# Expert stage: the decoded code is biased by VectorE from PSUM, without a copy by ScalarE

**Profiler page.** One profiled execution on the slowest core, in us unless ns is written; L12 is line 12 of the kernel. 1 busy time (PEld: TensorE's weight loads), 2 busy tenths in 40 slices (PEclk: granted clock), 3 DMA queues, 4 the chain that ended last, 5 costly groups with the idle time before them and its releaser, 6 DMA issues.

```text
span 1398.2 us, 34230 instructions
## 1 busy us (share of the span) xinstructions
PE 1236.3 (88%) x12232; PEld 622.2 (44%) x12232; DVE 1099.5 (79%) x3359; ACT 1093.8 (78%) x2708; POOL 1007.3 (72%) x724
## 2 busy tenths in 40 slices
PE   3943799999999999858999999999999999999995
PEld 3932466666666666623333333333333333333332
DVE  5682488888888888857878888888888888888883
ACT  0244467776777777339999999999999999999994
POOL 7731467657765776527798888888898888879884
PEclk8966899999999999869999999999999999999997
DMA  9564312222222231133313323232413322241410
GB/s 280 160 126 74 56 53 77 67 70 84 85 68 68 75 97 54 51 107 91 71 38 82 74 61 64 56 75 52 96 48 86 65 57 64 57 92 42 89 38 11
DMA packets 95704, 107.05 MB, mean 77 GB/s; under 512 B 12772, under 2 KB 92668, under 8 KB 95254
## 3 DMA queue, kind: packets, MB, share of 16 engines
q1 hardware_dynamic: 91184, 96.00, 26.6%
q10 hardware_dynamic: 2240, 5.08, 2.2%
q0 software_dynamic: 2112, 3.79, 1.0%
HBM read 67.88 MB, written 33.71 MB: 73 GB/s over the span
## 4 chain that ended last, share of the span: by engine, by line
ACT 28%; PE 11%; POOL 7%; DVE 4%; issue 4%; SPq 1%; DMA 0%; POOLq 0%; DVEq 0%; ACTq 0%
ACT ring L1076 18%; ACT arena L1088 9%; POOL arena L828 5%; PE code L1749 5%; PE ring L1736 5%; DVE arena L1484 4%; PE ring L1768 2%; POOL arena L836 1%; POOL arena L834 1%; ACT arena L1084 0%; DMA bias_codes<-arena 0%; ACT arena L1096 0%; SPq L618 0%; PE ring L1759 0%; SPq L623 0%
## 5 line engine op out<-in xcount | busy, mean ns | idle before, releaser
L1484 DVE TENSOR_TENSOR arena<-ring,arena 128x496 f32<-128x496 f32 x1008 | 611.5, 668 | 132.9 <-ACT ring L1076 129.1
L828 POOL TENSOR_TENSOR arena<-arena 128x992 f32<-128x992 f32 x264 | 608.2, 2316 | 114.1 <-ACT arena L1088 103.1
L1076 ACT ACTIVATE ring<-ring 128x496 f32<-128x496 f32 x1008 | 543.8, 689 | 12.0 <-PE ring L1736 11.1
L1736 PE MATMUL ring<-arena,w_stack 99*32 99x496 bf16 x6144 | 428.3, 375 | 25.9 <-DVE arena L1484 20.0
L1749 PE MATMUL code<-arena,w_pad 128*32 128x496 f32 x3072 | 389.0, 580 | 3.7 <-ACT arena L1092 3.3
L1736 PEld LDWEIGHTS ring<-arena,w_stack 99*32 99x32 bf16 x6144 | 159.7, 95 | 414.9 <-DVE arena L1484 253.1
L1088 ACT ACTIVATE arena<-ring 128x992 f32<-128x992 f32 x252 | 282.7, 1122 | 3.5 <-POOL arena L828 2.8
L1578 PE MATMUL ring<-arena 96*128 96x372 f32 x384 | 135.3, 489 | 1.4 <-ACT arena L932 0.9
L1749 PEld LDWEIGHTS code<-arena,w_pad 128*32 128x32 f32 x3072 | 96.6, 110 | 53.4 <-DVE arena L1484 17.8
L764 POOL TENSOR_TENSOR arena<-arena 128x372 f32<-128x372 f32 x96 | 91.9, 986 | 34.5 <-DVE arena L1324 34.5
L1627 PE MATMUL ring<-arena 128*128 128x376 f32 x192 | 78.5, 534 | 24.2 <-DVE arena L1319 16.0
(11 more groups left out here) (144 smaller groups left out, 1434.8 us busy)
## 6 DMA issues: line engine op xcount, KB each, us to landing
arena<-gates SPq DMA_DIRECT2D x48, 496.0 KB, 6.7
gates<-arena SPq DMA_DIRECT2D x16, 744.0 KB, 11.5
arena<-h_scratch SPq DMA_DIRECT2D x32, 279.0 KB
arena<-z_parts SPq DMA_DIRECT2D x144, 62.0 KB, 2.7
h_scratch<-arena SPq DMA_DIRECT2D x16, 279.0 KB
z_parts<-arena SPq DMA_DIRECT2D x48, 93.0 KB, 2.1
arena<-h_scratch SPq DMA_DIRECT2D x12, 372.0 KB
out_h<-arena SPq DMA_DIRECT2D x12, 372.0 KB
```

The source lines that it names most:

```text
L828: p_.tensor_tensor(spaces[quad % SPACES][:, j:j + 2], hid[:, POOL_DUOS.index(duo) % 2], gst[:, block // EB, j:j + 2], ALU.mult).then_inc(s ...
L1076: a_.activation(product, product, ACT.Gelu_apprx_tanh).then_inc(s_hid, 1)
L1484: v_.tensor_tensor(spaces[quad % SPACES][:, j + p], duo_bank(duo, p), gst[:, block // EB, j + p], ALU.mult).then_inc(s_gat, 1)
L1736: mm = t_.matmul(bank[32 * q:32 * q + 32], w1s[:, x + 32 * q:x + 32 * q + 32], zst[:, o, j + p], start=True, stop=True)
```

**Starting point.**

- median of three runs (lowest, highest): 1400.19 us (1399.41, 1402.47)
- profiled execution: its own time, its span: 1400.24 us, 1398.2 us
- TensorE matmuls busy: 1236.3 us, 88% of the span
- VectorE busy: 1099.5 us, 79%
- ScalarE busy: 1093.8 us, 78%
- GpSimd busy: 1007.3 us, 72%
- mean granted TensorE clock: 0.953 of full speed

**Reference program.**

```python
z = jnp.einsum('nd,sdr->nsr', xf, P)                 # 8 slots, 16 wide
scores = jnp.einsum('nsr,smr->nsm', z, C)            # 64 experts a slot
topv, topi = jax.lax.top_k(scores, K)                # K = 4
w = jax.nn.softmax(topv, axis=-1)
...
h = jax.nn.gelu(jnp.einsum('nsr,nskrh->nskh', z, W1g) + b1g)
yl = jnp.einsum('nskh,nskhr->nskr', h, W2g) + b2g
comb = jnp.einsum('nskr,nsk->nsr', yl, w)            # the "code", 128 wide
out = jax.nn.gelu(comb @ G1 + g1b) @ G2 + g2b
```

**Modification.** The bias is added by VectorE, which reads the code bank in PSUM itself, after its gates of duo 6 in the next tile. ScalarE's copy to SBUF and the buffer `comb` are gone, GpSimd keeps the multiplication by the scales, and TensorE's next decode waits for the add in place of the copy. The diff leaves the embedding stage as it is. The buffers behind `comb` in SBUF move up by its 496 words.

```diff
-        comb = c3(128, [TN])
...
-            def add_bias(tile):
-
-                wait_apart(pool, (s_comb, tile + 1), (s_bl, 32 * (tile + 1)))
-                p_.tensor_tensor(biased, comb, bias_t, ALU.add).then_inc(s_ba, 1)
+            def scale_code(tile):
+
                 pool.wait_ge(s_ba, tile + 1)
                 p_.tensor_tensor(code, biased, scale_t, ALU.mult).then_inc(s_cb, 1)
...
                     if duo == BIAS_AFTER and not first:
-                        add_bias(tile - 1)
+                        scale_code(tile - 1)
...
-            def copy_code(tile):
-                act.wait_ge(s_code, QUADS * (tile + 1))
-                a_.copy(comb, code_bank[:, 0:TN]).then_inc(s_comb, 1)
...
-                        if duo == COPY_AFTER:
-                            copy_code(tile - 1)
...
+            def add_bias(tile):
+
+                dve.wait_ge(s_code, QUADS * (tile + 1))
+                dve.wait_ge(s_bl, 32 * (tile + 1))
+                wait(dve, s_cb, tile)
+                v_.tensor_tensor(biased, code_bank[:, 0:TN], bias_t, ALU.add).then_inc(s_ba, 1)
...
                     if duo not in POOL_DUOS:
                         gate_duo(tile, duo)
+                    if not first and duo == COPY_AFTER:
+                        add_bias(tile - 1)
...
+            add_bias(TILES - 1)
             add_out(TILES - 1, 0, 1)
...
                 if quad == 0:
-                    wait(pe, s_comb, tile)
+                    wait(pe, s_ba, tile)
```

More of the change, by code:

```diff
@@ L412, in build @@
         s_gat, s_pg = sem("hidden_gated"), sem("hidden_gated_by_pool")
-        s_code, s_comb = sem("chunk_decoded"), sem("code_copied")
+        s_code = sem("chunk_decoded")
         s_f1, s_y1, s_f2, s_out = sem("g1_product"), sem("g1_gelu"), sem("g2_product"), sem("out_added")
@@ L848, in _ @@
                 pool_tile(tile, False)
-            add_bias(TILES - 1)
+            scale_code(TILES - 1)
         @block.scalar
@@ L1110, in _ @@
                 tile_act(tile, False)
-            copy_code(TILES - 1)
             gelu_out(TILES - 1)
```

**Effect.** Change in run time: -0.39%.

| | before | after |
|---|---|---|
| median (lowest to highest), 18 runs each | 1399.49 us (1396.88 to 1402.47) | 1394.76 us (1390.54 to 1398.17) |
| profiled execution, span | 1400.24, 1398.2 us | 1397.22, 1395.5 us |
| ScalarE busy | 1093.8 us | 1086.1 us |
| GpSimd busy | 1007.3 us | 996.1 us |
| VectorE busy | 1099.5 us | 1104.7 us |

The kernel is faster: over all 18 runs of each the ratio is 0.9961, 95% interval 0.9951 to 0.9971, or 5.5 us (4.1 to 6.9); the two medians by themselves differ by 4.7 us. The tile period is taken from the first and the eleventh gelu of the output stage: (1336.4 - 712.6) / 10 before, (1336.2 - 716.0) / 10 after. The ten periods of one trace lie within 0.04 us of each other.

The account below looks back on a forecast made before the run. ScalarE was taken to set the pace in the expert stage. From 1400.2 us, 2.9 us for eleven handovers plus 1.2 us at the end, 4.1 us, come off, giving 1396.1 us, range 1391.5 to 1400.0.

Parts of the forecast that it names:

- ScalarE sets the pace: Expert stage, twelve tiles, one every 62.4 us: ScalarE sets the pace, busy 61.2 us of that, VectorE only 51.9.
- The 0.45 us of the copy mostly becomes a wait on TensorE: Code bank handover: ScalarE saves 0.45 us a tile without the copy, but gets duo 10's bank about when it does now.
- The add fits into VectorE's idle 0.74 us and costs it nothing: VectorE's idle time from 1198.14 to 1198.88: an add of about 0.65 us fits there and costs VectorE nothing.
- GpSimd's relief is the 0.26 us that ScalarE is listed as waiting: Once a tile ScalarE waits 0.26 us for a GpSimd gate; without GpSimd's 1.23 us add that wait should go.
- The sum in the stream: Eleven handovers between tiles: the 0.26 us a tile stays as gain, 2.9 us in all; at best 0.71 us, 7.8 us.
- About 1.2 us off the end: After the last tile: ScalarE's copy becomes an add of similar length, GpSimd's 1.23 us add disappears, about 1.2 us off.
- The route to a slower kernel: Later handover starves ScalarE by more than the copy cost, 0.3 us a tile net, ending at 1402.3 us; slower: chance 0.06.

**Why the prediction was right.**

The prediction was 1396.1 us against 1400.2, 4.1 us less; measured are 1394.76 against 1399.49 us, ratio 0.9961 (0.9951 to 0.9971), or 5.5 us (4.1 to 6.9) less. Its sum was 2.9 us in the stream of tiles and 1.2 us at the end. In what follows a duo is a step of two PSUM banks of hidden values, 64 of them a tile, and the handover is the point, behind duo 7, where the code bank of the tile before is read and given free for the next decode.

The main cause is GpSimd's relief, not ScalarE's. With GpSimd's bias add left out of the old kernel and nothing else changed, so with ScalarE still copying and the buffers in their old places (the output then lacks the bias), the tile period fell from 62.37 to 61.87 us and the kernel took 0.9962 (0.9946 to 0.9977) of its time: as much as the whole change. With the whole change but an add of the same size back on GpSimd (the output then has the bias twice), the period was 62.31 us and the ratio 0.9991 (0.9980 to 1.0001): the gain was gone, with ScalarE free of its copy.

- **"ScalarE sets the pace"**: not where the change acts. In the old kernel GpSimd, which gates duos 7, 9, 12 and 15 and adds and scales the code in between, works from duo 7 to duo 15 without a break, and only their end, at about 1209.7, lets ScalarE start the gelu of duo 20 at 1209.79. While GpSimd's chain is the longer one, what ScalarE saves is waited for again. Without the add on GpSimd the other chain is the longer: in the kernel after, GpSimd waits 0.47 us for ScalarE there. So of the add's 1.23 us only a part counts, 0.50 us a tile when the add alone is left out.
- **"The 0.45 us of the copy mostly becomes a wait on TensorE"**: right in kind, and it was a little more than all. VectorE's add ends later than the copy did, TensorE's next decode waits 0.72 us for it where it waited 0.30 for the copy, and ScalarE's gelu of duo 10 starts 1.53 us after duo 9's in place of 0.88. That is 0.65 us given back for 0.45 us saved. What was sized too small is the way from TensorE's first product for duo 10 to its gelu: 0.25 us in the prediction, 0.46 us in the trace (1200.58 to 1201.04). When TensorE formed duo 10's hidden values ahead of that decode, the period fell to 61.61 us and the kernel to 0.9917 (0.9895 to 0.9938) of the old time.
- **"The add fits into VectorE's idle 0.74 us and costs it nothing"**: right in effect. It took 0.67 us beside running GpSimd gates. The gates behind it started 0.97 us after the gelu of their duo in place of 0.75, but VectorE's next idle time of 0.94 us took that up. It fits because it reads PSUM: with the copy kept and the same add reading two SBUF tiles, it took 2.48 us, the period rose to 63.14 us, and the kernel was slower, ratio 1.0050 (1.0029 to 1.0071).
- **"GpSimd's relief is the 0.26 us that ScalarE is listed as waiting"**: the mis-sized term. The relief is 0.55 us a tile in the trace of the change and 0.50 us when it is made alone. The listed idle time counts from an instruction's end, but ScalarE starts its next gelu before the last one has ended (a gelu of 1.07 us is followed 0.88 us after its start); a start that comes 0.13 or 0.42 us late shows as no idle time, or as 0.26 us.
- **The sum in the stream**: 0.26 us a tile predicted, 0.35 us measured. The two size errors, 0.2 us too little given back and 0.29 too little gained, nearly cancel. That the sum came so near is luck in this part.
- **"About 1.2 us off the end"**: right. With the change made for the last tile alone, the end took 9.33 us in place of 10.53. The profiled run of the change shows 2.07 us, because the first output product ran at the full granted clock there (1.05 us) and at half before (1.91 us). The change is not shown to cause that: in the kernel with only its last tile changed TensorE waited 2.09 us ahead of that product, against 2.10 us with the whole change, and ran it at half clock all the same.

The route to a slower kernel, a handover that starves ScalarE for more than the copy cost, did exist: 0.65 against 0.45 us. Net it cost 0.2 us a tile, and GpSimd's 0.55 us was over it.

Why the kernel with only its last tile changed gained 3.2 us (1.3 to 5.0) where its trace shows 1.2 us stays open. The handover itself was not tried at another place in VectorE's order.

**What to carry to other kernels.**

Where a chain of engines sets a late start, read the gaps from start to start, not the listed idle time: an engine whose instructions overlap hides a part of each delay. An engine that is busy longest over a whole tile need not set the pace in every stretch; look for the one that works there without a break. When an instruction moves between engines, ask of both what they release and when; here the 0.45 us freed on ScalarE gained next to nothing by itself, and the 1.23 us freed on GpSimd, of which some 0.5 us a tile counted, was the gain. If a bank's reader ends later, give the writer other work ahead of its wait. And let VectorE read PSUM directly where GpSimd is busy: the same add from two SBUF tiles can stand behind a GpSimd instruction.

**What the runs showed of the hardware.**

- A VectorE add of 128x496 float32 with one input in PSUM took 0.66 to 0.68 us whether GpSimd ran or not. With both inputs in SBUF it took 0.68 us beside an idle GpSimd and 2.48 us beside a running gate of 2.31 us. These are the instruction's durations over one kernel (min/median/max, ns):

```profile
L1490 DVE TENSOR_TENSOR arena<-arena x12: 676/2480/2483, 700.0 to 1389.9; 128x496 f32<-128x496 f32 x12
```

- And of the kernel after, the add from PSUM:

```profile
L1482 DVE TENSOR_TENSOR arena<-code,arena x12: 661/666/675, 702.8 to 1380.0; 128x496 f32<-128x496 f32 x12
```

- Near the end of the kernel, where TensorE has little left to do, its granted clock may fall from 1.00 to half, and the length of its last wait does not by itself tell whether it has. The first output product took 1.05 us (clock 1.00) after waits of 2.09, 2.10 and 2.70 us, and 1.91 to 1.92 us (clock 0.50) after waits of 1.99, 2.09, 3.29 and 3.40 us, each in another kernel. Two kernels waited 2.09 us and landed on either side. This stretch of the kernel before and of the kernel after (length, busy time of PE, PEld, DVE, ACT and POOL, then clock, DMA share and GB/s):

```profile
1383.30:1386.00 2.70, 1.91 (x2) 0.29 (x2) 0.00 (x0) 0.67 (x1) 0.02 (x1) 0.50 0.00 0
```

```profile
1381.90:1383.10 1.20, 1.05 (x2) 0.19 (x2) 0.00 (x0) 0.02 (x1) 0.04 (x1) 1.00 0.00 0
```

The Trainium skill, in "TensorE: Matmul & The Clock Gate", section "Part 1: The HAM clock gate", says that where the clock changes depends on a phase that does not start with the kernel, so one kernel differs from run to run. The seven traces, one of each kernel, are compatible with that but do not show one kernel differing from itself. So the 0.86 us at the end of the trace is not counted here as an effect of the change; whether a shorter wait makes the full clock more likely stays open.
